# A fused attention and expert layer on eight cores: other layouts of the input and of the hidden rows, and another split of the buffers

## The diff under test

- The host gives x only. x is turned to bf16 in four DMAs of 1024 rows. The first goes ahead of the weights, the second behind them, the third and the fourth when the blocks 2 and 4 come up. A block's transposed operand is read from `xbf` by eight transposing DMAs.
- Stage 1 goes block by block (Q, K, V), not by pairs of blocks.
- `hsp2` is gone. Stages 4 and 5 load h tile by tile (256 KB) from `hsp` into four slots, instead of four tiles (1024 KB) at a time into two halves.
- Stage 4 has four staging slots for `inter` instead of two, and three pairs of PSUM banks for the second matmul instead of two.
- Stage 5 has three buffers for `inter` tiles instead of five, and loads two tiles ahead instead of four. It has three pairs of banks instead of two, and starts its loads when all stores of stage 4 have landed.

```diff
-    ISG_END = 9216 + 5 * 4096 + 2 * 512
+    ISG_END = 7168 + 4 * 1024 + 3 * 4096 + 2 * 512
...
-    emit_xpiece(0)
-    for pi, (koff, pref) in enumerate(((0, "wc"), (1024, "wck"), (2048, "wcv"))):
+    XCN = min(4, NB) if NB >= 1 else 1
+    XCR = S // XCN
+    dma("gpsimd", "xq0", xbf_d[0:XCR, :], x_d[0:XCR, :])
+    for koff, pref in ((0, "wc"), (1024, "wck"), (2048, "wcv")):
...
-        if pi == 0:
-            emit_xpiece(1)
-    emit_xpiece(2)
-    emit_xpiece(3)
-    xbc_done = dma("gpsimd", "xbc", xbf_d[:, :], x_d[:, :])
...
+    for b in range(NB):
+        while xq_emitted < XCN and xq_emitted * XCR <= (b + 2) * 512:
+            i = xq_emitted
+            wait("gpsimd", "sT", P_cnt["sT"])
+            dma("gpsimd", "xq%d" % i, xbf_d[i * XCR:(i + 1) * XCR, :],
+                x_d[i * XCR:(i + 1) * XCR, :])
+            xq_emitted += 1
+        wait("sync", "xq%d" % min((b * 512) // XCR, XCN - 1), 16)
         wait("sync", "sT", xblk_T[buf])
         for c in range(NCH):
             xv = dma("sync", xchan, A[:, xoff + c * 512: xoff + (c + 1) * 512],
-                     xbft_d[c * 128:(c + 1) * 128, b * 512:(b + 1) * 512])
+                     xbf_d[b * 512:(b + 1) * 512, c * 128:(c + 1) * 128],
+                     transpose=True)
...
-                dma("scalar", "h%d" % slot,
-                    hsp2_d[:, tt:tt + 1, :].rearrange("p a d -> p (a d)"),
-                    A[:, 15360 + slot * 1024: 15360 + (slot + 1) * 1024])
...
+    def load_ht(ec, t):
+        slot = t % 4
+        wait("sync", "sT", ht_free_T[slot])
+        ht_ld[slot] = dma("sync", "hg%d" % slot,
+                          ht4(slot), hsp_d[t * 128:(t + 1) * 128, :])
...
+        for t in range(min(3, NT)):
+            load_ht(ec, t)
         for t in range(NT):
+            slot = t % 4
+            if t + 3 < NT:
+                load_ht(ec, t + 3)
...
-                gi = (esl * 2 + g0 // 128) % 2
-                pb_pair = (6, 7) if gi == 0 else (2, 3)
+                gi = (esl * 2 + g0 // 128) % 3
+                pb_pair = ((6, 7), (2, 3), (0, 1))[gi]
...
-                istg = (g0 // 128) % 2
+                istg = (esl * 2 + g0 // 128) % 4
...
+    for qn in ("gpsimd", "sync"):
+        for isc in ("is0", "is1", "is2", "is3"):
+            wait(qn, isc, P_cnt[isc])
+        wait(qn, "sT", p4_T_done)
...
     def load_it(t):
-        slot = t % 5
+        slot = t % 3
...
-        b0 = (t % 2) * 2
+        pr = ((0, 1), (2, 3), (6, 7))[t % 3]
...
-        if t + 4 < NT:
-            load_it(t + 4)
+            load_it(t + 2)
```

More of the change, by code:

```diff
@@ L35, in build_nc @@
     x_d = nc.dram_tensor("x", [S, D], F32, kind="ExternalInput").ap()
-    xt_d = nc.dram_tensor("xt", [D, S], F32, kind="ExternalInput").ap()
     wqkv_d = nc.dram_tensor("wqkv", [D, 3 * D], F32, kind="ExternalInput").ap()
@@ L52, in build_nc @@
     xbf_d = nc.dram_tensor("xbf", [S, D], BF16, kind=SCR).ap()
-    xbft_d = nc.dram_tensor("xbft", [D, S], BF16, kind=SCR).ap()
     qsp_d = nc.dram_tensor("qsp", [NCH, 128, S], BF16, kind=SCR).ap()
     hsp_d = nc.dram_tensor("hsp", [S, D], BF16, kind=SCR).ap()
-    hsp2_d = nc.dram_tensor("hsp2", [128, NT, D], BF16, kind=SCR).ap()
     intersp_d = nc.dram_tensor("intersp", [ES, G, D], BF16, kind=SCR).ap()
@@ L66, in build_nc @@
     B = sb("arenaB", [128, max(S * NCH, ISG_END)], BF16)
-    C_ = sb("arenaC", [128, max(NT * 1024, NT * 512 + S + 512 + NT * 64 + QC
-                                + 2 * min(4, NT) * 1024 + 64)], BF16)
+    C_ = sb("arenaC", [128, max(NT * 1024, NT * 512 + S + 512 + NT * 64 + QC + 4096 + 64)], BF16)
     FP = sb("arenaF", [128, 2048], F32)
@@ L92, in build_nc @@
     F1B, INB, F2B, ISG = 0, 2048, 3072, 7168
-    ITO = 9216
-    PTO = ITO + 5 * 4096
+    ITO = ISG + 4 * 1024
+    PTO = ITO + 3 * 4096
     CHANNELS = ["xq0", "xq1", "xq2", "xq3", "sm", "wo", "bout", "cb", "tie", "hfm",
@@ L205, in build_nc @@
     xblk_T = [0, 0]
-    def load_xblk(b):
+    xq_emitted = 1
+    for b in range(NB):
         buf = b % 2
@@ L210, in load_xblk @@
         xchan = "xa%d" % buf
-        wait("sync", xq_chan(b), 16)
+        while xq_emitted < XCN and xq_emitted * XCR <= (b + 2) * 512:
[5 more added lines that the diff above has]
+        wait("sync", "xq%d" % min((b * 512) // XCR, XCN - 1), 16)
         wait("sync", "sT", xblk_T[buf])
@@ L254, in v_mms @@
-    def v_mms(b):
-        xoff = XB0 + (b % 2) * 4096
+                     xbf_d[b * 512:(b + 1) * 512, c * 128:(c + 1) * 128],
+                     transpose=True)
+        wait("tensor", xchan, xv)
+        for kind in ("Q", "K"):
+            koff = 0 if kind == "Q" else 1024
+            for m in range(NCH):
+                pbi = m % 4
+                sem, val = bank_free[pbi]
+                wait("tensor", sem, val)
+                tv = 0
+                for k in range(NCH):
+                    if b == 0 and m == 0:
+                        wait("tensor",
+                             ("wc%d" if kind == "Q" else "wck%d") % k, 16)
+                    lhsT = A[:, k * 3072 + koff + m * 128:
+                             k * 3072 + koff + m * 128 + 128]
+                    rhs = A[:, xoff + k * 512: xoff + (k + 1) * 512]
+                    tv = t_mm(pb[pbi][:], lhsT, rhs, k == 0, k == NCH - 1,
+                              inc=(k == NCH - 1))
+                wait("scalar", "sT", tv)
+                wait("scalar", "sm", sm_done)
+                if kind == "Q":
+                    slot = m % 2
+                    qchan = "qs%d" % slot
+                    wait("scalar", qchan, P_cnt[qchan])
+                    qsl = QS[:, slot * 512: slot * 512 + 512]
+                    cv = c_op("activation", qsl, pb[pbi][:], AF.Identity,
+                              inc=True, bias=BQ[:, m:m + 1])
+                    wait("scalar", "sC", cv)
+                    dma("scalar", qchan, qsp_d[m, :, b * 512:(b + 1) * 512], qsl)
+                else:
+                    cv = c_op("activation",
+                              B[:, m * S + b * 512: m * S + (b + 1) * 512],
+                              pb[pbi][:], AF.Identity, inc=True,
+                              bias=BQ[:, 8 + m:8 + m + 1])
+                bank_free[pbi] = ("sC", cv)
@@ L279, in v_mms @@
                 bank_free[pbi] = ("sV", vv)
[L281 to L304, removed]
+        xblk_T[buf] = P_cnt["sT"]
     qkv_T_done = P_cnt["sT"]
@@ L362, in build_nc @@
         xrl_t = [0, 0]
-        if qt == 0:
-            wait("sync", "xbc", xbc_done)
         for sub in range(2):
@@ L564, in build_nc @@
         wait("scalar", "sV", hv1)
-        dma("scalar", "h%d" % slot1,
-            hsp2_d[:, tt1:tt1 + 1, :].rearrange("p a d -> p (a d)"),
-            A[:, 15360 + slot1 * 1024: 15360 + (slot1 + 1) * 1024])
         h_spill[slot1] = dma("scalar", "h%d" % slot1,
@@ L686, in build_nc @@
         return finish_early()
-    htb_free = [0, 0]
-    htb_ld = [0, 0]
+    ht_free_T = [0, 0, 0, 0]
+    ht_ld = [0, 0, 0, 0]
     wait("sync", "h0", P_cnt["h0"])
@@ L693, in build_nc @@
     inner_free_T = [0, 0, 0, 0]
-    istg_free = [0, 0]
+    istg_free = [0, 0, 0, 0]
     HT4 = PQ + QC
-    HBS = min(4, NT)
     def ht4(slot):
         return C_[:, HT4 + slot * 1024: HT4 + (slot + 1) * 1024]
[L701 to L716, removed]
+    def load_ht(ec, t):
[3 more added lines that the diff above has]
+                          ht4(slot), hsp_d[t * 128:(t + 1) * 128, :])
     for ec in range(4):
@@ L719, in build_nc @@
         gev_c = 0
+        for t in range(min(3, NT)):
+            load_ht(ec, t)
         for t in range(NT):
-            gbn = ec * NBT + t // HBS
-            slot = (gbn % 2) * HBS + t % HBS
-            wait("tensor", "hg%d" % (gbn % 2), htb_ld[gbn % 2])
+            slot = t % 4
+            if t + 3 < NT:
+                load_ht(ec, t + 3)
+            wait("tensor", "hg%d" % slot, ht_ld[slot])
             if ec == 0 and t % (NT // 4) == 0:
@@ L737, in build_nc @@
                           qtr == 0, qtr == 3, inc=(c == NCH - 1))
-            if t % HBS == HBS - 1:
-                htb_free[gbn % 2] = tv
-                load_htb(gbn + 2)
+            ht_free_T[slot] = tv
             selview = A[:, 0:NCH * SELC].rearrange("p (c e g) -> p c e g",
@@ L876, in build_nc @@
     p4_T_done = P_cnt["sT"]
-    it_free_T = [0, 0, 0, 0, 0]
+    it_free_T = [0, 0, 0]
     pt_free_T = [0, 0]
-    hbt_free = [0, 0]
+    ht2_free = [0, 0, 0, 0]
     y_slot_dma = [0, 0]
     pt_ld = [0, 0]
[L882 to L890, removed]
+    it_ld = [0, 0, 0]
+    ig_ld = [0, 0, 0]
+    ib_ld = [0, 0, 0]
+    hld_t = [0, 0, 0, 0]
+    for qn in ("gpsimd", "sync"):
+        for isc in ("is0", "is1", "is2", "is3"):
+            wait(qn, isc, P_cnt[isc])
+        wait(qn, "sT", p4_T_done)
     wait("scalar", "sT", p4_T_done)
@@ L930, in load_it @@
                 ib_ld[slot] = dma("gpsimd", "ib%d" % slot, dst, src_ap)
[L932 to L941, removed]
+        hslot = t % 4
```

(41 more changed lines are left out.)

## The computation

```python
qkv = x @ W_qkv + b_qkv                      # 1024 -> 3 * 1024
attn = softmax(q @ k.T / 32)
x = layernorm(x + (attn @ v) @ W_out + b_out)          # the hidden rows h
grouped = x.reshape(..., 256, 16, 1024)                # groups of 16 rows
logits = grouped @ controller + tie                    # 64 expert slots
perm = (logits == max of logits over the 16 rows)      # one row per group and slot
sel = grouped picked by perm                           # 64 x 256 x 1024
inner = relu(sel @ f1 + bias)                          # 1024 -> 64 per slot
inter = inner @ f2                                     # 64 -> 1024 per slot
out = inter put back to its row by perm, summed over slots
y = layernorm(x + out)
```

## Where the time went without the edit

| what | value |
|---|---|
| time, median of 2 (us) | 2516.54 (2510.41 to 2522.68) |
| time of the profiled execution (us) | 2512.65 |
| its span, slowest core (us) | 2511.1 |
| spans of the eight cores (us) | 2449.9 to 2511.1 |
| mean granted TensorE clock, share of full | 0.848 to 0.860 |
| PE busy / ScalarE / VectorE | 77% / 22% / 21% |
| PE busy in 0 to 100, and in 100 to 200 us | 26.63 us, 22.74 us |
| DMA share in 0 to 100, 100 to 200, 200 to 300 us | 1.01, 1.02, 0.26 |
| `xbf<-x`, one DMA of 8192 KB, issue to landing (us) | 204.7 |
| `intersp<-arenaB`, 128 DMAs of 256 KB, median to landing (us) | 2.7 |
| `arenaB<-intersp`, 128 DMAs of 256 KB, median to landing (us) | 15.7 and 10.8 |
| `arenaA<-xbf`, 32 DMAs of 256 KB, median to landing (us) | 2.7 |
| `arenaB<-hsp`, 5 transposing DMAs of 4096 x 128, time on SyncE's queue (us) | 4.2 to 6.9 each |

### Its profile

One profiled execution on the slowest core, in us unless ns is written; L12 is line 12 of the kernel. 1 busy time (PEld: TensorE's weight loads), 2 busy tenths in 40 slices (PEclk: granted clock), 3 DMA queues, 4 the chain that ended last, 5 costly groups with the idle time before them and its releaser, 6 DMA issues.

```text
span 2511.1 us, 35741 instructions; the slowest of 8 cores (2449.9 to 2511.1 us)
## 1 busy us (share of the span) xinstructions
PE 1945.1 (77%) x13161; PEld 1299.0 (52%) x13216; DVE 516.8 (21%) x840; ACT 554.2 (22%) x1121; POOL 128.9 (5%) x242
## 2 busy tenths in 40 slices
PE   2415889889839999999999999996367677774654
PEld 0102334348727887777778887774143434341221
DVE  0000110011001001111111111111413433432555
ACT  0001213212202222222222222221053433431000
POOL 2000000010000000000000000000002020112110
PEclk9757999999969999999999999998665655565887
DMA  9994210229960011111100011102454656556996
GB/s 147 130 115 52 68 38 30 76 54 114 117 112 22 22 39 35 35 35 47 35 31 17 31 39 35 35 26 54 104 171 161 193 165 194 181 163 198 296 305 220
DMA packets 200597, 247.37 MB, mean 99 GB/s; under 512 B 112304, under 2 KB 147120, under 8 KB 194480
## 3 DMA queue, kind: packets, MB, share of 16 engines
q0 software_dynamic: 26080, 92.42, 20.1%
q1 hardware_dynamic: 78480, 85.54, 11.9%
q10 hardware_dynamic: 95872, 67.13, 9.1%
HBM read 203.22 MB, written 109.05 MB: 124 GB/s over the span
## 4 chain that ended last, share of the span: by engine, by line
PE 59%; DMA 22%; DVE 6%; another core or an unknown queue 4%; issue 3%; SPq 2%; ACT 2%; DVEq 2%; ACTq 0%; POOL 0%; POOLq 0%
PE pb L134 51%; PE pb L131 7%; DMA intersp<-arenaB 7%; DMA y<-arenaF 5%; DMA qsp<-qstage 4%; DMA arenaC<-hsp 3%; SPq L120 2%; DMA arenaA<-xbft 1%; DVE arenaB L141 1%; DVEq L143 1%; DVE arenaF L143 1%; DMA arenaB<-intersp 1%; DVE arenaA L141 1%; DMA arenaB<-f1b 1%
## 5 line engine op out<-in xcount | busy, mean ns | idle before, releaser
L134 PE MATMUL pb<-arenaA,arenaB 128*128 128x256 bf16 (+1 forms) x4032 | 582.8, 289 | 72.5 <-DMA arenaA<-qsp 48.7
L134 PE MATMUL pb<-arenaA 128*128 128x512 bf16 x1817 | 470.2, 393 | 195.6 <-ACT qstage L141 107.4
L134 PE MATMUL pb<-arenaA,arenaC 128*128 128x256 bf16 x4120 | 539.8, 274 | 23.5 <-DVE arenaA L141 19.1
L134 PEld LDWEIGHTS pb<-arenaA,arenaB 128*128 128x128 bf16 (+1 forms) x4032 | 415.1, 105 | 181.7 <-issue 127.1
L134 PEld LDWEIGHTS pb<-arenaA,arenaC 128*128 128x128 bf16 x4120 | 402.8, 98 | 77.9 <-issue 30.3
L141 ACT ACTIVATE arenaA<-pb,smalls 128x256 bf16<-128x256 f32 x512 | 240.7, 473 | 821.2 <-PE pb L131 780.2
L134 PEld LDWEIGHTS pb<-arenaA 128*128 128x128 bf16 x1856 | 182.1, 100 | 437.1 <-issue 255.7
L134 PE MATMUL pb<-arenaB 128*128 128x512 bf16 (+1 forms) x375 | 158.5, 508 | 148.6 <-DVE arenaF L141 64.8
L143 DVE RECIPROCAL arenaF<-pb 128x256 f32<-128x256 f32 x16 | 28.1, 1758 | 880.7 <-PE pb L131 880.7
L134 PEld LDWEIGHTS pb<-arenaB 128*128 128x128 bf16 (+1 forms) x384 | 39.9, 109 | 260.9 <-issue 246.5
L131 PE MATMUL pb<-arenaA,arenaB 128*128 128x256 bf16 (+1 forms) x576 | 166.2, 289 | 0.0
(11 more groups left out here) (55 smaller groups left out, 942.0 us busy)
## 6 DMA issues: line engine op xcount, KB each, us to landing
arenaC<-hsp SPq DMA_DIRECT2D x32, 1024.0 KB, 5.5
intersp<-arenaB POOLq DMA_DIRECT2D x128, 256.0 KB, 2.7
hsp<-arenaA ACTq DMA_DIRECT2D x64, 256.0 KB, 2.4
arenaB<-intersp SPq DMA_DIRECT2D x64, 256.0 KB, 15.7
arenaB<-intersp POOLq DMA_DIRECT2D x64, 256.0 KB, 10.8
y<-arenaF ACTq DMA_DIRECT2D x32, 512.0 KB, 8.6
xbf<-x POOLq DMA_DIRECT2D x1, 8192.0 KB, 204.7
arenaA<-xbft SPq DMA_DIRECT2D x64, 128.0 KB, 3.3
```

The source lines that it names most:

```text
L134: e.matmul(o, l, r, start=st, stop=sp))
```

## Expected

The prediction saw time lost to DMAs: starting reads and stage 4's staging slots, with stage 5 near full DMA share. Terms -100, +30, -45, +10 and +15 summed to -90 us, giving 2425 us, range 2345 to 2505.

## On the chip

The kernel now needs 5.3% less time.

The changed kernel takes **2381.67 us** (median of 11 runs, 2370.3 to 2389.02) against 2513.55 us for the kernel before, measured beside it. The ratio is 0.9466, with a 95% interval of 0.9445 to 0.9488: faster by 5.3%, or 132 us. The forecast was 2425 us, with a range of 2345 to 2505. Medians are over all runs, but ratios and intervals leave out those runs in which the cores of one die ran at a lower clock than the others (one of the ten of the kernel before, at 2659.55 us).

What follows compares the result with a forecast made beforehand.

Steps and rivals of the forecast that it cites:

- The change leaves 20 MB of reads ahead, so TensorE runs steadily from about 115 us: -100 us.: Stage 1 start: 20 MB of reads instead of 44 MB bring steady TensorE work from 216 to about 115 us, -100 us.
- The transposes cost SyncE's queue about 8 us a block, so they hide.: Stage 1: a block's eight transposing DMAs cost about 8 us against some 48 us of matmuls, so they hide.
- The two later pieces of x stall the Q stores: +30.: Stage 1: later x pieces, 4 MB or 20 us each, meet Q stores of blocks 2 and 4 and stall them, +30 us.
- Four staging slots give back most of the 56 us: -45.: Stage 4: four slots return most of the 56 us of VectorE's slot waits that reach TensorE, -45 us.
- Loading h by single tiles adds to the waits: +10.: Stage 4: loading h by single tiles adds to the 28.8 us of waits for it, +10 us.
- Stage 5 moves the same bytes at full DMA rate; less prefetch costs +15.: Stage 5: the same bytes move at full DMA rate, and less prefetch costs +15 us.

## Review

### Why the prediction was right, and where its terms were not

**The main cause.** The kernel took 2381.67 us where it had taken 2513.55, and two things made it so. First, 44 MB of f32 reads (x, its transpose and the weights) stood in GpSimd's queue ahead of steady work in the QKV stage, and the change leaves 20 MB there. With that amount alone changed in the kernel before, it took 2417.89 us, and the stage ended 105 us earlier. Second, the expert stage had only two staging slots for its results, and the change gives it four. With four slots alone it took 2438.59 us, and the stage took 345.6 us instead of 421.8. The change together ended the QKV stage 88.6 us earlier, made the expert stage 75.3 us shorter, and gave back 28.0 us in the output stage. These three come to -135.9 us, and the median span fell by 135.4; the other stages together moved by under 3 us (medians of cores need not add up). The forecast had the two causes and the sign of the loss right, and the time lies in its range of 2345 to 2505. Its total of -90 us was 42 us short of the measured 132. By stage it had -70 us for QKV (-100 and +30), -35 for the experts (-45 and +10) and +15 for the output; the expert stage is where it was furthest off.

**"The change leaves 20 MB of reads ahead, so TensorE runs steadily from about 115 us: -100 us."** The mechanism was right. The estimate divided 44 MB by the 216 us that they took, which gives 98 us for 20 MB, and in the trace the DMA share was 0.95 from 80 to 92 us and 0.01 from 110 us on. It then added some time for the first transposes; with the 23 us that it named the sum would be 121 us and not 115. TensorE ran steadily from 92 us, since the transposes ran inside those 98 us and not behind them. The Trainium skill says in "Trainium Kernel Development and Optimization", "Key Constraints", that DMAs issued from SyncE, ScalarE and GpSimd run on the same 16 DMA engines and interleave. By that, a small store on one queue shares the engines with the bulk reads of another. The trace agrees: a 128 KB store of Q, issued by ScalarE, held the chain of the kernel before up for 9 to 31 us in the jam, and it takes 1.9 us in the median over all 64.

**"The transposes cost SyncE's queue about 8 us a block, so they hide."** Right for the later blocks and wrong for the first. The eight transposing DMAs of a block took 1.24 us each in the median (9.9 us a block), and TensorE never waited for one after the start, although one of 14.2 and one of 14.1 us stand beside the third and the fourth piece of x. At the start, at full DMA load, several took 5 to 8 us each to issue, and the last operand of the first block landed at 92 us, 67 us after its piece of x. Before, with plain loads, TensorE had started at 46 us and had done 95 recorded matmuls by 92 us, some 20 us of work at the 0.216 us that one takes in steady work. The kernel with plain loads and the same 20 MB ahead ended the stage 16 us earlier than the changed one, although it had the slower order, and by 100 us it was 82 recorded matmuls ahead (111 on core 4, against 29), or some 18 us. So the late start is the likely cause of those 16 us; what the transposes cost by themselves was not measured.

**"The two later pieces of x stall the Q stores: +30."** The mechanism was right and the size a little high. The third piece was issued at 177.4 us and a Q store of 17.05 us stood in the chain at 179.5 us. Over the whole stage TensorE waited 22.4 us for the staging of Q (19.1 to 24.8 us on the eight cores).

**The order of the blocks was given no term.** This is the step that was left out in the QKV stage. With the order alone changed the kernel took 2474.74 us (ratio 0.9849), and the stage ended 41 us earlier. In pairs, both halves of the x buffer come free only when the pair is done, so TensorE waited for its next operand at three pair starts, 21.9 us in all. Block by block, one half is refilled while the other is used. Besides, the K and V matmuls of the first block, which need no store, filled part of the jam: 253 recorded matmuls in the first 200 us instead of 147. The gain in the jam overlaps with that of the smaller volume, and the transposes take some of it back: 105 us (volume alone) and 41 us (order alone) come to more than the 89 that the change brought. Volume and order together without transposes were not tried.

**"Four staging slots give back most of the 56 us: -45."** Right in kind and mis-sized; it measured -76 us. The term took TensorE's waits for VectorE (56.1 us) as all that could come back. The expert stage shows two parts. These are its windows on the slowest cores, first of the kernel before, then of the kernel after (start and end, length, busy us of PE, PEld, DVE, ACT, POOL, granted clock, DMA share, GB/s):

```profile
1875.50:2294.20 418.70, 309.71 (x1516) 156.80 (x1514) 153.50 (x225) 157.49 (x284) 68.62 (x127) 0.57 0.55 173
```

```profile
1776.50:2132.70 356.20, 289.99 (x1516) 165.53 (x1514) 153.88 (x225) 160.15 (x284) 68.66 (x127) 0.60 0.70 205
```

On these cores TensorE's idle time fell from 109.0 to 66.2 us. But its busy time for the same 1516 recorded matmuls fell too, from 309.7 to 290.0 us, while the granted clock of the stretch, a mean of its two levels (1.2 and 2.4 GHz), rose from 0.57 to 0.60. The medians of the eight cores say the same: idle 121.2 to 65.6 us, busy 303.3 to 280.9 us, clock 0.58 to 0.62; with four slots alone they are 63.6 us, 282.8 us and 0.64. So some 56 us came back as waits, all of the row that the forecast started from and not only most of it, and some 22 us more as busy time at a higher clock, for which the forecast had no term. Which of the two drove the other is not shown. Among the cores of the changed kernel the clock does not go with less idle time: core 2 had 76.9 us idle, a clock of 0.69 and 256.6 us busy, core 1 had 59.7 us idle, 0.59 and 294.9 us.

**The third pair of PSUM banks was given no term, rightly.** Alone, with two staging slots, it changed nothing: 2514.13 us, ratio 1.0001 (0.9983 to 1.002). Together with four slots it was not tried by itself. TensorE's wait was named after VectorE's copy out of the bank, but VectorE stood behind a store that had not landed. Only two results could wait for their stores, and a further pair of banks ahead of them changed nothing in that.

**"Loading h by single tiles adds to the waits: +10."** Nothing of it shows. In the expert stage TensorE waited 28.2 us for h against 26.2 in the same stretch before, and the stage took as long (346.5 us) as with the four slots alone and loads of four tiles at a time (345.6 us).

**"Stage 5 moves the same bytes at full DMA rate; less prefetch costs +15."** The sign was right and the reason wrong. The stage lost 28.0 us (209.9 to 237.9), and the DMA share of its middle fell from 0.98 to 0.87: it was no longer bound by bytes. Nor did the shorter prefetch of `inter` cost it: with five buffers and four tiles ahead, as before, it took 238.8 us. What cost it is the load of h. The chain of the kernel before goes through the stores of y, two of whose pieces are:

```profile
2331.88 9.12 DMA y<-arenaF
...
2342.71 10.75 DMA y<-arenaF
```

The chain of the kernel after in the output stage goes through the loads of h:

```profile
2155.84 11.16 DMA arenaC<-hsp
2167.34 1.86 PE pb L130 x4
...
2176.74 10.71 DMA arenaC<-hsp
2187.79 1.87 PE pb L130 x4
...
2197.20 10.90 DMA arenaC<-hsp
```

and its timeline, ScalarE's queue:

```profile
2155.45 0.35 ACTq L116 DMA_DIRECT2D y<-arenaF  x1
2155.84 0.46 ACTq L116 DMA_DIRECT2D arenaC<-hsp  x1
...
2176.28 0.36 ACTq L116 DMA_DIRECT2D y<-arenaF  x1
2176.74 1.25 ACTq L116 DMA_DIRECT2D arenaC<-hsp  x1
```

ScalarE issues the two in the order of its program (2155.45 and 2155.84 us). So the load of h for the tile after next is issued only when the 512 KB store of y for the last tile has been issued, which waits for the whole normalization. SyncE had issued the loads of `inter` for the same tile at 2171.42 us, 5.3 us before the load of h at 2176.74. The load then lands some 11 us later, and one round of this chain, three tiles, takes 20.2 to 20.9 us. Before, h came four tiles at a time into two halves, so its load had several tiles of time, and TensorE had no wait for it in this stage. With the load of h on SyncE's queue alone, where it follows the loads of `inter` by 1.3 us, the stage took 214.2 us and the kernel 2356.66 us, and the DMA share rose to 1.02. The Trainium skill says in "DMA: Bandwidth & Descriptors", "Queues, rings and completion order", that on each DMA engine the descriptors of a queue are consumed in the order of its ring. By that, the load also has the 512 KB of y ahead of it. No run parts this from the late issue. But on SyncE's queue two 256 KB loads of `inter` stand ahead of it, the same number of bytes; that the load took longer to land there (13.0 against 8.4 us) and the stage was still shorter speaks for the late issue.

### What to carry to other kernels

Put into the starting queue only what the first steady work needs. Later conversions are best placed where no small store waits (here two of them met the Q stores, at 22.4 us in all; another place was not tried). Before replacing plain loads by transposing ones, look at what the first block waits for; here they did not hide there. Before sizing a gain from a wait, follow the wait to its end: TensorE waited for VectorE, VectorE for a store, and only more slots for that store helped. When a load moves to smaller pieces, look at which engine issues it and what that engine has to finish first; here the forecast blamed the shorter prefetch of another tensor, and the place of the load on ScalarE was the cause.

### What the runs showed of the hardware that had not been expected

- Transposing DMAs (512 x 128, bf16) issue in 1.24 us each on SyncE's queue in quiet times. Under a full DMA load they took 5.2, 6.9 and 7.8 us, and 18.6 us in the worst case; two later ones took 14.2 and 14.1 us, in windows with a DMA share of 0.92 (177 to 200 us) and 0.88 (272 to 292 us). The issue itself slows down, not only the landing.
- The mean granted TensorE clock of the whole profiled execution rose from 0.848 to 0.860 on the cores before to 0.875 to 0.892 after. Both stretches that gained time had a low clock before: 0.55 between 100 and 200 us, where it is 0.96 after, and 0.57 in stage 4, where it is 0.60.
- In the kernel with 20 MB ahead and otherwise unchanged, attention took 1081.5 and 1081.9 us on two neighbouring cores and 1112 to 1118 us on the six others. In one of the two, the QKV stage was the longest of all (478.7 against 431 to 440 us). Nothing here explains it; medians over the cores were used so that it does not enter the comparison.
